# TensorE's waits moved from semaphore instructions onto the first weight load of a group

**Profiler page.** How to read it: one execution, slowest core, us unless ns; L and a number is a source line. 1 busy time by engine, 2 the same in 40 slices (tenths; PEclk the granted TensorE clock), 3 DMA queues, 4 the chain that set the end, 5 groups by cost and what they waited for, 6 DMA issues and landing times.

```text
span 2371.7 us, 47143 instructions; the slowest of 8 cores (2354.2 to 2371.7 us)
## 1 busy us (share of the span) xinstructions
PE 2185.2 (92%) x20126; PEld 1328.4 (56%) x20126; DVE 774.7 (33%) x1925; ACT 1369.8 (58%) x1666; POOL 218.0 (9%) x181
## 2 busy tenths in 40 slices
PE   7997998999999989989878799999999999999997
PEld 3553654545545455445444466666666666666665
DVE  3434434344333343443412132222223322222221
ACT  2794788998999989999999222222222222222222
POOL 2000000000000000000111311111111111111110
PEclk8999999999999999999899899999999999999999
DMA  9500100001000000000392511100111111111000
GB/s 146 88 15 3 28 8 13 13 6 28 8 6 21 6 17 11 6 11 8 83 169 47 109 45 45 44 20 27 45 45 45 45 45 45 45 45 45 19 8 30
DMA packets 52554, 88.57 MB, mean 37 GB/s; under 512 B 3200, under 2 KB 35968, under 8 KB 51328
## 3 DMA queue, kind: packets, MB, share of 16 engines
q0 software_dynamic: 16784, 33.56, 9.2%
q1 hardware_dynamic: 35568, 52.00, 6.6%
HBM read 93.94 MB, written 25.17 MB: 50 GB/s over the span
## 4 chain that ended last, share of the span: by engine, by line
PE 80%; ACT 8%; DVE 8%; DMA 2%; issue 2%; POOL 0%; POOLq 0%; SPq 0%; DVEq 0%
PE ps L794 18%; PE ps L776 18%; PE ps L270 12%; PE ps L434 11%; PE ps L481 8%; ACT work L450 8%; PE ps L363 5%; PE ps L625 4%; DVE qkv L281 4%; DVE work L811 2%; PE ps L300 2%; DMA qkv<-w 1%; DVE stat L304 1%; PE ps L514 1%; PE ps L668 1%
## 5 line engine op out<-in xcount | busy, mean ns | idle before, releaser
L450 ACT ACTIVATE work<-ps,cb 128x1024 bf16<-128x1024 f32 (+3 forms) x1152 | 1123.3, 1059 | 158.8 <-PE ps L434 152.4
L784 ACT ACTIVATE work<-ps,b_s 128x256 bf16<-128x256 f32 x512 | 243.8, 476 | 794.7 <-PE ps L776 794.7
L794 PE MATMUL ps<-qkv,work 128*128 128x512 bf16 x2048 | 526.7, 380 | 21.3 <-DVE work L811 20.9
L776 PE MATMUL ps<-work,xT 128*128 128x256 bf16 x4096 | 533.2, 273 | 1.5 <-DVE work L518 1.5
L776 PEld LDWEIGHTS ps<-work,xT 128*128 128x128 bf16 x4096 | 401.9, 98 | 158.3 <-issue 2.3
L481 PEld LDWEIGHTS ps<-qkv,work 128*128 128x128 bf16 x8448 | 395.0, 98 | 157.1 <-issue 34.0
L434 PE MATMUL ps<-qkv 64*128 64x512 bf16 (+3 forms) x2304 | 432.2, 370 | 42.4 <-ACT work L450 37.7
L481 PE MATMUL ps<-qkv,work 128*128 128x65 bf16 x8448 | 440.9, 194 | 3.0 <-DVE work L500 2.2
L270 PE MATMUL ps<-xT,work 128*128 128x512 bf16 x1024 | 340.3, 386 | 54.5 <-DVE qkv L281 50.2
L794 PEld LDWEIGHTS ps<-qkv,work 128*128 128x128 bf16 x2048 | 198.3, 98 | 209.7 <-issue 31.1
L270 PEld LDWEIGHTS ps<-xT,work 128*128 128x128 bf16 x1024 | 79.5, 97 | 210.8 <-issue 197.6
(11 more groups left out here) (42 smaller groups left out, 744.4 us busy)
## 6 DMA issues: line engine op xcount, KB each, us to landing
work<-x SPq DMA_DIRECT2D x16, 1024.0 KB, 5.1
out<-work SPq DMA_DIRECT2D x16, 1024.0 KB, 4.0
attn_s<-work SPq DMA_DIRECT2D x64, 128.0 KB, 1.7
xT<-w POOLq DMA_DIRECT2D x8, 1024.0 KB, 14.9
work<-attn_s SPq DMA_DIRECT2D x16, 512.0 KB, 6.3
qkv<-w POOLq DMA_DIRECT2D x16, 512.0 KB, 9.3
xT<-xb POOLq DMA_DIRECT2D x7, 1024.0 KB, 45.5
work<-wqk POOLq DMA_DIRECT2D x7, 512.0 KB, 6.1
```

Of the source, the lines that this page charges most:

```text
L450: lambda: sc.activation(pb, ps, AF.Exp, bias=cb[:, 8 * p + g : 8 * p + g + 1], scale=0.125),
L776: r = t.matmul(bank(4 + ui % 2)[:, 0:TB], w1[:, FF * f + 128 * hc : FF * f + 128 * hc + 128], x2T[b % 2][:, TB * f : TB * f + TB], start=f ...
L784: lambda: sc.activation(hbuf[ui % 4], bank(4 + ui % 2)[:, 0:TB], AF.Gelu, bias=b1[:, hc : hc + 1]),
L794: r = t.matmul(bank(2 * c + oh), hbuf[ui % 4][:, 128 * c : 128 * c + 128], w2[hc][:, 512 * oh : 512 * oh + 512], start=hc == 0, stop=hc == 31)
```

**Old kernel.**

- time, median of 3 runs: 2373.16 us (2372.25 to 2375.81)
- profiled execution, time: 2373.32 us
- its slowest core, span: 2371.7 us
- spans of the 8 cores: 2354.2 to 2371.7 us
- TensorE matmuls busy: 2185.2 us (92%), 20126 instructions
- TensorE weight loads busy: 1328.4 us (56%)
- mean of one weight load of L776: 98 ns
- ScalarE busy: 1369.8 us (58%)
- VectorE busy: 774.7 us (33%)
- granted TensorE clock, mean of a core: 0.986 to 0.993 of full speed

**Reference program.**

```python
qkv = x @ c_attn_kernel.T + c_attn_bias
q, k, v = split(qkv)                        # 16 heads of 64
p = softmax(causal(q * 0.125 @ k.T))
x = layernorm(x + (p @ v) @ c_proj_kernel.T + c_proj_bias)
h = gelu(x @ w1 + b1)                       # 1024 -> 4096
x = layernorm(x + h @ w2 + b2)              # 4096 -> 1024
```

**Patch.** The lane of TensorE is fused as those of ScalarE and VectorE are: of the waits that are still needed ahead of a group, the last in the list is put on the first instruction that the group emits, and the others stay semaphore instructions. The groups' functions already return their first and last matmul; the one that did not, the warm-up, now does. On TensorE the wait stands on the weight load of that first matmul.

```diff
--- before.py
+++ after.py
@@ -34,7 +34,7 @@
         self.sem = nc.alloc_semaphore("s_" + name)
         self.count = 0
         self.items = []
-        self.fuse = name in ("act", "dve")
+        self.fuse = name in ("act", "dve", "pe")
 
     def put(self, emit, *after, mark=True):
 
@@ -223,9 +223,11 @@
     t_warm = dve.put(lambda: v.memset(sq[0], 0.0))
 
     def warm():
+        a = None
         for _ in range(30):
             r = t.matmul(bank(6), ones, sq[0], start=True, stop=True)
-        return r
+            a = a or r
+        return a, r
     pe.put(warm, t_warm, t_ones)
```

**Effect.** Run time went down by 0.9%.

With the waits on the weight loads the kernel took 2350.99 and 2352.74 us, against 2372.7 us before: a ratio of 0.991, with a 95% interval of 0.9886 to 0.9933. (Two further runs, 2529.22 and 2564.76 us, were disturbed by a lower granted clock on four of the cores; they raise the plain median of the four to 2440.98 us and are left out of the comparison, and so are such runs of the kernel before and of the experiments: one with the met instructions put back, three with the scores alone fused, three with the rest alone, two with the waits given twice.) The profiled execution took 2350.99 us; its slowest core is core 7, with a span of 2349.4 us. The program has 44767 instructions where it had 47143, so 2376 semaphore instructions of TensorE are gone.

A forecast was written before the change was run, and what follows sets the result against it. TensorE following itself bounds the MLP; ScalarE and TensorE share attention's limit. (104 + 33) x 0.08 = 11 us, plus small additions, less what ScalarE takes back, made 12 us: 2361 us, range 2338 to 2375 us.

The forecast's parts named there:

- a wait that is met early costs nothing visible in the MLP: MLP: TensorE follows itself without a gap, so almost nothing was expected from the change there.
- 0.08 us of the 0.14 us: Attention, behind the eviction: estimated share of the semaphore instruction in the issue before TensorE works again.
- The few nanoseconds: Thousands of waits met early: some nanoseconds on top of the 11 us.
- a quarter of the 131 waits behind the exponential: Attention: 33 waits counted at 0.08 us each, since most lie where ScalarE sets the pace.
- the count behind VectorE: Attention: the 104 waits behind the eviction of L281 counted in full, at 0.08 us each.
- the others, as few: The few other waits: some gain on top of the 11 us, no size of their own given.
- the next wait on ScalarE: It takes back part of what comes on top of the 11 us; no size of its own given.
- 11 us of the sum: Attention: (104 + 33) x 0.08 us, the waits behind the eviction and a quarter of those behind the exponential.
- The rival: MLP: weight loads carrying waits no longer start ahead; about 100 us more, ending at 2473 us; slower was given 0.10.
- The 0.21 us: MLP: the weight load of a group starts this long before its first matmul, while the group before still runs.

The follow-up runs named there:

- the rest alone: Against the kernel before, only the waits of value products, warm-up, output projection with its transposes, and MLP were fused; 2368.90 to 2374.69 us, ratio 0.9992.
- the waits given twice: The kernel before with the last semaphore instruction ahead of each TensorE group given twice; 2403.66, 2404.47 and 2423.94 us, ratio 1.0181.

**Why the prediction was right in kind, and a little small.**

The main cause of the measured gain of 0.9% is that a late release in attention (one for which TensorE already stands waiting) reaches TensorE's weight load 0.09 us sooner, at close to 200 places on the path that sets the end. In the chain of waits of one core, the time between a release by VectorE and TensorE's work, which the chain calls issue, falls from 21.9 to 6.8 us (156 releases of 0.14 us before, 142 of 0.05 us after) and behind ScalarE from 5.3 to 2.3 us; 3.5 us of short stops between matmuls, for which the chain names no releaser, go with them. That is 21.6 us, and attention on this core ends 20.0 us earlier. The runs isolate it: with 2339 already met semaphore instructions put back ahead of the waits the kernel kept its whole gain (ratio 0.9908 to the kernel before); with a second one behind each wait in the kernel before, the 0.14 us grew to 0.24 us and the two shorter of three runs took about 33 us more (2403.66 and 2404.47 us against 2370.96 us). So the price belongs to instructions between release and load, not to their number in the program.

The Trainium skill, page "Perfetto Trace Analysis", section "Per-engine timelines", draws TensorE's instruction as pushed into a wait queue after decoding, and an instruction of the sequencer alone as holding the sequencer until it has executed; only then is the next one decoded. By that, a weight load behind a semaphore instruction is decoded after the release, and one that carries the wait before it. The traces agree, with 0.14 us against 0.05 us, and 0.24 us with two instructions; the page gives no duration for it, and no run shows the decoding itself.

- The prediction said that a wait that is met early costs nothing visible in the MLP, and expected almost nothing there. That held: what follows the last attention store took 1051.7 us against 1051.3 us as a mean of the cores, and moving the waits of only the MLP, the output projection and the value products gave a ratio of 0.9992 (0.9982 to 1.0001).
- It put 0.08 us of the 0.14 us down to the semaphore instruction. It was 0.09 us, the right mechanism and nearly the right size. The few nanoseconds that it also gave to each of the thousands of waits that are met early did not show: 2339 met instructions put back cost nothing.
- It counted a quarter of the 131 waits behind the exponential, 33. The chain had 38, and moving the waits of the score matmuls alone gave 0.25%, about 6 us. That is twice what 33 x 0.08 us gives, and it includes the short stops, of which 18 of 68 were left in that run. All 130 or so of these waits together became 4.2 us shorter on one core, about a third of 0.09 us each, so a quarter was near.
- The step that was too small is the count behind VectorE. It took the 104 waits of the q and k projections in full and left the others, as few, to be balanced by what ScalarE would take back. The chain had 156 releases behind VectorE: 101 ahead of the projections to q and k, 26 ahead of those to v, 18 ahead of the transposes of the attention output, 9 ahead of the sums of squares and 2 ahead of value products. Moving the waits of just these groups, without the value products, gave 0.59%, 14 us.
- It expected the next wait on ScalarE to take part of the gain back. Little of that came: 21.6 us of issue left the chain and attention ended 20.0 us earlier on that core, while ScalarE's own waits behind the scores fell from 152.7 to 133.4 us. So 11 us of the sum became some 20 us, and 12 us was forecast.
- The rival was that a weight load with a wait no longer starts ahead of the matmuls before it, which was to cost about 100 us for two groups in each of the 512 MLP units. It did not show: where each unit has its wait, ahead of the four matmuls out of the hidden layer, the load still starts 0.11 us before its matmul, as before. The price was also counted too high. The 0.21 us that the prediction read belongs to the eight matmuls into the hidden layer, of whose 512 groups only 16 carry a wait; with 528 carried waits in the MLP in place of 1024, 98 ns each come to about 52 us.

**What to carry to other kernels.**

Count the releases on the path, not the waits in the program: here 2376 waits were moved, and close to 200 of them made most of the gain. The chain of waits in the profile gives both the number and the price, as the issue between the releaser and the next piece of the waiting engine; compare it with an engine whose waits are already carried by the instructions. What has to be done before a group should stand ahead of its last wait, where 2339 instructions cost nothing here, and nothing between that wait and the work.

**What the runs showed of the hardware.**

A semaphore instruction on a value that is already met cost nothing ahead of a wait (2339 of them: 2348.85 to 2352.26 us with them, 2350.99 and 2352.74 us without) and about 0.10 us behind one (0.14 to 0.24 us of issue), so the second of two instructions on the same wait is as dear as the first. A wait that is carried and met early doesn't keep TensorE from loading weights ahead: at the 512 MLP groups that carry the GELU's wait the load started 0.11 us before its matmul with the wait on it and without (median of 288 groups each).
